# Softmax-weighted values of two key tiles issued together, every fourth unit instead of every second

### Which function is being tuned?

```python
scores = jnp.einsum('bqhd,bkhd->bhqk', q, k) * scale     # 16 heads of 16
attn = jax.nn.softmax(scores, axis=-1)
out = jnp.einsum('bhqk,bkhd->bqhd', attn, v).reshape(b, n, c)
```

### What was edited?

In the step loop of layers 1 and 2, `values` is no longer called in every second step for one key tile, but in every fourth step for two key tiles in a row. The second of the two keeps its step; the first moves two steps later. The work and its results are the same.

```diff
                     u -= LAGV
-                    if u >= 0 and u % 2 == 1:
-                        values(l, u // GU, u % GU // 2)
+                    if u >= 0 and u % 4 == 3:
+                        for kt in (u % GU // 2 - 1, u % GU // 2):
+                            values(l, u // GU, kt)
                     if s in TURN_AT:
                         turn_shift(l, TURN_AT.index(s))
```

### Where does the old version spend its time?

How to read it: one execution, slowest core, us unless ns; L and a number is a source line. 1 busy time by engine, 2 the same in 40 slices (tenths; PEclk the granted TensorE clock), 3 DMA queues, 4 the chain that set the end, 5 groups by cost and what they waited for, 6 DMA issues and landing times. The chain is left out here.

```text
span 458.7 us, 7790 instructions; the slowest of 8 cores (452.9 to 458.7 us)
## 1 busy us (share of the span) xinstructions
PE 395.0 (86%) x2960; PEld 317.7 (69%) x2960; DVE 274.5 (60%) x611; ACT 217.4 (47%) x464; POOL 156.0 (34%) x240
## 2 busy tenths in 40 slices
PE   7789878996888999998977989999898977888777
PEld 5678567886775666577966966665597965555466
DVE  0842685553677767437466677765457444999442
ACT  3374322521045566844613056657735323977333
POOL 1893593100027400915020048205641013756010
PEclk9899995998889999999999789999999998999999
DMA  7996000898623200000096542200000779000000
GB/s 211 338 328 182 1 1 0 202 132 103 115 66 144 96 4 3 3 4 9 12 126 81 61 140 94 73 3 4 2 11 0 89 90 259 3 0 1 1 0 23
DMA packets 14224, 34.56 MB, mean 75 GB/s; under 512 B 1626, under 2 KB 10459, under 8 KB 12444
## 3 DMA queue, kind: packets, MB, share of 16 engines
q1 hardware_dynamic: 14188, 34.08, 34.1%
HBM read 24.90 MB, written 0.95 MB: 56 GB/s over the span
## 5 line engine op out<-in xcount | busy, mean ns | idle before, releaser
L1093 ACT ACTIVATE probsT<-ps 128x512 f32<-128x512 f32 x128 | 69.9, 594 | 39.1 <-PE ps L761 38.2
L430 POOL TENSOR_TENSOR rstd<-veps,neg_half 128x2 f32<-128x2 f32 x15 | 10.5, 700 | 171.1 <-DVE veps L1315 147.6
L761 PE MATMUL ps<-q_ring,k_ring 128*128 128x256 f32 x256 | 53.1, 299 | 4.2 <-DMA q_ring<-shift 3.4
L1432 DVE TENSOR_REDUCE neg_max<-ps 128x1 f32<-128x512 f32 x64 | 42.6, 687 | 19.5 <-PE ps L722 19.5
L761 PEld LDWEIGHTS ps<-q_ring,k_ring 128*128 128x128 f32 x256 | 44.8, 198 | 11.7 <-ACT probsT L1093 4.6
L1425 DVE TENSOR_REDUCE neg_part<-ps 128x2 f32<-128x512 f32 x64 | 40.6, 684 | 18.8 <-PE ps L714 18.8
L583 PE MATMUL ps<-ones 128*128 128x128 f32 x344 | 48.6, 297 | 2.3 <-DVE msq L1598 1.3
L1154 ACT ACTIVATE hid_hi<-ps,vec 128x256 fp32r<-128x256 f32 x56 | 26.5, 473 | 50.8 <-PE ps L937 50.8
L583 PEld LDWEIGHTS ps<-ones 128*128 128x128 f32 x344 | 46.1, 212 | 3.8 <-DVE msq L1598 1.3
L460 POOL TENSOR_TENSOR w_lo<-w,w_hi 128x256 fp32r<-128x256 f32 x64 | 47.4, 772 | 0.0
L1554 DVE TENSOR_TENSOR hid_lo<-ps,hid_hi 128x256 fp32r<-128x256 f32 x56 | 23.4, 422 | 29.7 <-ACT ps L1155 29.7
(11 more groups left out here) (160 smaller groups left out, 961.8 us busy)
## 6 DMA issues: line engine op xcount, KB each, us to landing
w<-in_w SPq DMA_DIRECT2D x8, 1024.0 KB, 7.7
k_ring<-stage SPq DMA_DIRECT2D x18, 256.0 KB, 6.4
q_ring<-stage SPq DMA_DIRECT2D x15, 256.0 KB, 10.8
ada_rest<-in_ada_w SPq DMA_DIRECT2D x1, 3584.0 KB, 27.2
w_qkv<-in_wqkv SPq DMA_DIRECT2D x4, 768.0 KB, 6.8
k_ring<-sel_rows SPq DMA_DIRECT2D x1, 2560.0 KB
w_o<-in_wo SPq DMA_DIRECT2D x3, 512.0 KB, 3.4
rows<-in_rows SPq DMA_DIRECT2D x1, 1152.0 KB, 14.6
```

The lines of the kernel that those rows point to most:

```text
L761: last = mm(ps[:, TS[u % 2], NC * j:NC * (j + 1)], k_ring[:, i, P * kt:P * (kt + 1)], q_ring[:, c, i, :], start=True, stop=True)
L1093: A(probsT[:, u % PT, :], ps[:, TS[u % 2], :], ACT.Exp).then_inc(S["exp_done"], 1)
L1432: V.tensor_reduce(neg_max[:, gg, qt, j:j + 1], ps[:, bank, :], AX.X, ALU.max, negate=True).then_inc(S["max_done"], 1)
```

### How long did it take before?

| what | value |
|---|---|
| median of 3 runs | 459.77 us (459.07 to 460.8) |
| span of the profiled execution, slowest core | 458.7 us |
| spans of the 8 cores | 452.9 to 458.7 us |
| TensorE busy | 395.0 us (86%) |
| VectorE busy | 274.5 us (60%) |
| ScalarE busy | 217.4 us (47%) |
| stretch 137 to 197 us (attention of layer 1), TensorE, VectorE, ScalarE busy | 57.55, 38.92, 38.69 us of 60 |
| `values` matmuls (L774) | 512, 376 to 404 ns each, 40.5 us busy in all |

### Faster or slower?

Run time went up by 0.73%.

The kernel after took 463.09 us (median of 4 runs, 462.67 to 463.98), the kernel before in the same comparison 460.05 us (459.07 to 460.8). The ratio is 1.0073, with a 95% interval of 1.0049 to 1.0097: slower by 2.3 to 4.5 us. The profiled execution has a span of 460.9 us (458.7 before).

A forecast was written before the change was run, and what follows sets the result against it. TensorE was taken to set the pace under peaks, with ScalarE standing behind two score banks at a layer's end. Terms 3.5 + 0.8 - 1.3 = +3.0 us, shaded to +2.4, gave 462.2 us, range 458.3 to 465.0.

The forecast's parts named there:

- The end of a layer: Last 20 units of layers 1 and 2, without peaks: doubled calls lose 0.35 us at 5 merges a layer, 3.5 us.
- The projection part: It waits about 0.5 us for the normalisation in 8 places, eating those groups' switch savings and more: 0.8 us lost.
- The switches: TensorE, full-width to 32-column matmuls: 32 removed, 0.09 us in and as much out, about half saved at most calls.
- The free gain: The other five merges under peaks in each layer save 0.13 us each, 1.3 us in all.
- the last step: The summed loss of 3.0 us was shaded to 2.4 us, since turns fall into some of the gaps.

### Why was the prediction right in direction and size, and where its terms were off?

**The main cause.** The kernel is slower because the doubled values call is too long for what surrounds it. In the last 20 units of each layer TensorE hands the scores to ScalarE through only two banks; ScalarE empties them and stands while TensorE works through 16 values matmuls. That cost the last three of a layer's eight groups (5 to 7) 1.54 us a layer, 3.1 us in all; the length of a group is the time from one take-out of a group's output by ScalarE to the next. When the calls were doubled there alone, the three groups took 7.26, 6.81 and 4.48 us, as in the change (6.42, 6.54, 4.05 before); with the calls doubled everywhere else but single there, 6.45, 6.52 and 4.05. With four banks in place of two, doubled calls took 0.5 us a layer less than single ones.

**The end of a layer.** Predicted: 3.5 us lost, because both banks are full when the doubled call starts, ScalarE drains them in 1.1 us and then stands. Measured 3.1 us. The mechanism was right, and the sum nearly. Its parts were less so: the prediction counted 5 merged calls of 0.35 us a layer, and there are 6 in the three groups, of 0.26 us on average. In the trace the banks were not full, as 0.70 us of exponentials was left when the call started; the next scores were ready 1.71 us after that start, so ScalarE stood 1.01 us. The loss isn't even either: 0.84, 0.27 and 0.43 us in the three groups. Why not is open.

**The projection part.** Predicted: it stands about 0.5 us for the normalisation in 8 places, which eats what the switches save in its group and 0.1 us more, 0.8 us in all. The wait was there: moving the part behind the next doubled call shortened the group from 8.76 to 8.16 us, where the same move left single calls at 8.47. So doubling cost 0.60 us of waiting and saved 0.31 in switches, net 0.29 us a group and not 0.1. This term was sized too small by a factor of near 3. The timeline shows only 0.40 us at the projection; the weight load of the third scores behind a take-out waits too, 0.28 us, and ScalarE can start that take-out only after the doubled call. How the 0.60 us divides between such places was not measured.

**The switches.** Predicted: 0.19 us for a switch there and back, and half of it where the removed call stood before a turn or a projection part; the sum then used 0.13 us, between the two and without a reason. With the projection part later, a group saved 0.31 us for two merges, 0.155 each. By the rows of the traces there was more to save: the four single calls of a group take 2.20 us to the instruction behind them, the two doubled ones 1.90, and two switches in of 0.09 go, 0.48 us together. Part of it was lost again to ScalarE: with the projection part later, one unit of scores still came 0.38 us after its peak and not 0.24, as its weight load waited 0.31 us for an exponential. The Trainium skill says in TensorEngine Tiling (Array Packing), under Tiling Modes, that "Changing tiling mode (not just tile) drains the TensorE"; the trace agrees, with 0.33 us from the scores to the 32-column matmuls against 0.24 us between full-width ones, and with 1.00 us for 16 of them against 2 x 0.57 us.

**The free gain, where the sum was wrong.** Predicted: five merges a layer under peaks without a projection part, 1.3 us saved. That was a miscount: of the 16 merges of a layer 6 lie in the last three groups and 8 in groups 1 to 4, which all carry a projection part, so only the two of group 0 are free. Group 0 itself, from its first exponential to its take-out, takes one of two lengths, about 9.55 or 10.8 us before and 9.45 or 10.65 after, which makes the gain 0.1 us a layer, 0.2 us in all.

**What offset it.** The errors in the projection part and in the free gain go the same way: they make the forecast loss too small. So does the last step, which took 0.6 us off the sum of 3.0 because turns would fall into some of the gaps; no run shows that, and the sum as it stood was nearer to the 3.0 us measured. Group 1 gave a little back: it was irregular before (8.47 to 10.2 us, median 8.98), and doubled calls made it 8.81 to 8.84 in 15 of 16 cases, for the reason told in the last section. Summed over the medians, the groups lost 4.4 us, less 0.2 in group 0, so 4.2 us, at the upper end of the timed interval of 2.3 to 4.5 us; the timed difference of the medians is 3.0 us. By means over the cores of the two profiled executions the attention grew by 1.8 us a layer, 3.6 us in all, because more cores took the short length of group 0 in the execution after (mean 10.44 us before, 10.02 after). What sets that length was not found. So the forecast of +2.4 us owes part of its closeness to luck: to these offsets, of which it knew nothing.

### What carries over to other kernels?

Batching small matmuls to save mode switches lengthens the stretch in which TensorE feeds nobody. Before batching, compare the time from the start of the batch until its consumer gets new work (here 1.7 us: the batch 1.0, a turn, the next scores) with the work that the consumer has left at that start (here 0.7 us of exponentials, and never more than two banks of 0.57), stage by stage: the stage in which TensorE did little else lost most. And look at what each removed piece stood in front of: here it had hidden the wait of the projection part, and moving that part behind the batch turned the change from 0.7% slower to 0.7% faster than the kernel before.

Ask of such a pair of changes, too, what each is worth alone. With the projection part moved and the calls left single, groups 1 to 7 summed to 51.02 us a layer; with the calls doubled as well, to 50.99. What doubling won under the peaks (1.45 us, a third of it in group 1, where it hid the slow copy told of below) it lost at the end (1.42). Doubling under the peaks alone, with the part moved, would by these lengths take about 49.6 us a layer, an estimate that no run tested.

### What did the runs show of the hardware that was not expected?

A small copy on VectorE (128x256, L1446) takes 0.29 us as a rule, but up to 2.0 us in the kernel before when GpSimd runs its subtractions of split weights (L460) at the same time. From the timeline of the kernel before, layer 1, group 1:

```profile
143.40 5.54 POOL L460 TENSOR_TENSOR w_lo<-w,w_hi 128x256 fp32r<-128x256 f32 x8
...
147.08 2.01 DVE L1446 COPY rec_x<-rec 128x256 f32<-128x256 f32 x1
...
149.15 0.44 PE L793 MATMUL ps<-ident,rec_x 128*128 128x128 f32 x2 [1.68 <-DVE rec_x L1446]
```

The copy ends at 149.09, GpSimd's run of subtractions at 148.94, and TensorE waits 1.68 us for it; this is the extra length of group 1. In the kernel after, the doubled call lies between the copy and its use: copies of up to 0.88 us in that place made nobody wait, where one of 0.86 us cost 0.52 us of waiting before. It doesn't always suffice: on one core the copy took 2.88 us, TensorE waited 1.88 us for it and the group took 12.24 us. The reciprocal just ahead of the copy kept its 0.20 us beside the same GpSimd work. The Trainium skill lists in GPSIMD Engine Reference, under Specifications, that GpSimd's SBUF interfaces are shared with VectorE; these durations agree with that. But no run here took GpSimd's work away, so the cause is argued and not shown.
